# State space stage: inputs of 12 of 16 states formed on TensorE, and the C products divided between GpSimd and VectorE

### What does this kernel compute?

```python
dA = jnp.exp(dt[..., None] * A[None, None])
dBx = (dt * uT)[..., None] * Bm[:, :, None, :]
def combine(c1, c2):
    a1, b1 = c1
    a2, b2 = c2
    return (a2 * a1, a2 * b1 + b2)
_, hstates = jax.lax.associative_scan(combine, (dA, dBx), axis=1)
y = jnp.einsum('blin,bln->bli', hstates, Cm) + D * uT
y = y * jax.nn.silu(gate)
return jnp.einsum('bli,hi->blh', y, out_proj_w)
```

### What does the change do?

States are handled in eight pairs (duos) per block. For duos 0 and 4, VectorE forms both scan inputs in one instruction of 1024 elements. For the other six, `dt * u` is transposed once per block on TensorE (`turn`), ScalarE copies it out, and four matmuls with 256 columns each multiply it with diagonal matrices that hold B; the scans read the result from PSUM. GpSimd builds these matrices once per batch row. The decays move to SBUF with three buffers of a duo each, and `h` and `hc` have two buffers of a duo each. The C product of a duo is one instruction of 1024 elements, on VectorE for duo 3 and on GpSimd for the others. The hardware loops become unrolled code. The second half of `w_in` is loaded again for each batch row, as `h` and `hc` lie in its place. `res` lies in the place of the diagonal matrices.

```diff
+DUOS = NSTATE // 2
+OWN = (0, 4)
+DIAG = tuple(j for j in range(DUOS) if j not in OWN)
+MINE = (3,)
@@ -85,12 +92,14 @@
         eps = s.sb("eps", [P, 1])
         pause = s.sb("pause", [P, 1])
         x_sb = s.sb("xT", [P, KD, SEQ])
-        res = s.sb("res", [P, TB, D])
         u = s.sb("u", [P, NBLK, SEQ])
         gate = s.sb("gate", [P, NBLK, SEQ])
         dt = s.sb("dt", [P, NBLK, SEQ])
-        bc_all = s.sb("bc_all", [P, BC, SEQ])
+        c_all, b_own = s.sb("c_all", [P, NSTATE, SEQ]), s.sb("b_own", [P, 2 * len(OWN), SEQ])
+        diag = s.sb("diag", [P, TB, len(DIAG), P, 2])
         work = s.sb("work", [P, 8, SEQ])
+        dtu, dtuT = s.sb("dtu", [P, 2, SEQ]), s.sb("dtuT", [P, 2, TB, P])
+        bT = s.sb("bT", [P, TB, NSTATE])
         stats = s.sb("stats", [P, TB, 6])
         mv = s.sb("mv", [P, TB, 2])
@@ -98,37 +107,67 @@
         conv_acc = [work[:, 6, :], work[:, 7, :]]
         e_sp, ln_sp, ser_sp = [work[:, 0:2, :], work[:, 6:8, :]], work[:, 2:4, :], work[:, 4:6, :]
-        low, bc_rows = bc_all[:, BC - 1, :], bc_all[0:BC, NSTATE - 1, :]
-        dtu = work[:, 0, :]
-        dbx = [work[:, 1, :], work[:, 2, :]]
-        h = [work[:, 4, :], work[:, 5, :]]
-        hc = [work[:, 6, :], work[:, 7, :]]
+        low, bc_rows = c_all[:, NSTATE - 1, :], c_all[0:BC, NSTATE - 2, :]
+        decay, dbx_own = [work[:, 2 * i:2 * i + 2, :] for i in range(3)], work[:, 6:8, :]
+        h, hc = ([w_in_sb[:, k, INNER:].rearrange("p (a n) -> p a n", a=2) for k in ks] for ks in ((0, 1), (2, 3)))
+        res = diag[:, :, :, :, :].rearrange("p a j n i -> p (a j n i)")[:, 0:TB * D].rearrange("p (t n) -> p t n", t=TB)
         proj = s.ps("proj", [P, 2, BANK])
-        decay = s.ps("decay", [P, 4, BANK])
+        dbx_ps = s.ps("dbx", [P, 2, TB, P, 2])
         y_ps = s.ps("y", [P, 2, BANK])
...
+            def turn(n):
+                b, blk = n // NBLK, n % NBLK
+                out = bank(b, "turn", blk)
+                pe.wait_ge(dtu_ready, n + 1)
+                for t in range(TB):
+                    mm = pe.transpose(out[:, t * P:(t + 1) * P], dtu[:, n % 2, t * P:(t + 1) * P], id_sb[:, :])
+                mm.then_inc(proj_full, 1)
+            def inputs(g):
+                b, blk, j, n = parts(g)
+                i = rank_pe[g]
+                if i >= 2:
+                    pe.wait_ge(h_ready, 2 * on_pe[i - 2] + 2)
+                if j == DIAG[0]:
+                    pe.wait_ge(turned, n + 1)
+                    if blk == 0:
+                        pe.wait_ge(diag_ready, TB * (b + 1))
+                for t in range(TB):
+                    mm = pe.matmul(dbx_ps[:, i % 2, t, :, :].rearrange("p n a -> p (n a)"), dtuT[:, n % 2, t, :],
+                                   diag[:, t, DIAG.index(j), :, :].rearrange("p n a -> p (n a)"), start=True, stop=True)
+                mm.then_inc(dbx_ready, 1)
+            def sums(g):
+                b, blk, j, n = parts(g)
+                if j == 0 and n >= 2:
+                    pe.wait_ge(y_taken, n - 1)
+                multiplied(pe, g)
+                for i in range(2):
+                    mm = pe.matmul(y_ps[:, n % 2, :], id_sb[:, :], hc[g % 2][:, i, :], start=(j == 0 and i == 0),
+                                   stop=(j == DUOS - 1 and i == 1))
+                mm.then_inc(hc_summed, 1)
...
+                turn(NBLK * b)
+                start = NBLK * DUOS * b
+                mine_pe = [g for g in on_pe if g // (NBLK * DUOS) == b]
+                inputs(mine_pe[0])
+                inputs(mine_pe[1])
+                for g in range(start, start + NBLK * DUOS):
+                    blk, j = parts(g)[1:3]
+                    if j == 4 and blk + 1 < NBLK:
+                        turn(NBLK * b + blk + 1)
+                    if g in mine_pe and mine_pe.index(g) + 2 < len(mine_pe):
+                        inputs(mine_pe[mine_pe.index(g) + 2])
+                    if g > start:
+                        sums(g - 1)
+                sums(start + NBLK * DUOS - 1)
...
-                def decays(blk, first):
-                    for n in range(NSTATE):
-                        if not (first and n < 4):
-                            act.wait_ge(h_ready, (NBLK * b + blk) * NSTATE + n - 3)
-                        act.activation(decay[:, n % 4, :], pick(dt, blk), ACT.Exp,
-                                       scale=a_sb[:, bass.ds(blk * NSTATE + n, 1)]).then_inc(decay_ready, 1)
...
+                def turned_out(n):
+                    act.copy(dtuT[:, n % 2, :, :], filled(act, b, "turn", n % NBLK).rearrange("p (t n) -> p t n", t=TB)).then_inc(turned, 1)
+                turned_out(NBLK * b)
+                for g in range(NBLK * DUOS * b, NBLK * DUOS * (b + 1)):
+                    blk, j, n = parts(g)[1:]
+                    if g % (NBLK * DUOS) >= 3:
+                        act.wait_ge(h_ready, 2 * (g - 2))
+                    for i in range(2):
+                        c = blk * NSTATE + 2 * j + i
+                        act.activation(decay[g % 3][:, i, :], dt[:, blk, :], ACT.Exp, scale=a_sb[:, c:c + 1]).then_inc(decay_ready, 1)
+                    if j == 4 and blk + 1 < NBLK:
+                        if n >= 1:
+                            act.wait_ge(dbx_ready, len(DIAG) * n)
+                        turned_out(n + 1)
...
+        def product(eng, g):
+            b, blk, j, n = parts(g)
+            eng.wait_ge(h_ready, 2 * g + 2)
+            if g >= 2:
+                eng.wait_ge(hc_summed, g - 1)
+            if blk == 0:
+                sem = c_in[j // 2]
+                eng.wait_ge(sem, 16 * (1 if j < 6 else 3) * (b + 1))
+            return eng.tensor_tensor(hc[g % 2], h[g % 2], c_all[:, 2 * j:2 * j + 2, :], ALU.mult)
...
+            for b in range(BATCH):
+                pool.wait_ge(bT_ready, b + 1)
+                pool.wait_ge(small_in, 6 * 16)
+                if b:
+                    pool.wait_ge(stored, 16 * b)
+                for t in range(TB):
+                    for lo, hi in ((1, 4), (5, 8)):
+                        first, shape = DIAG.index(lo), [P, hi - lo, P, 2]
+                        ins = pool.tensor_tensor(diag[:, t, first:first + hi - lo, :, :],
+                                                 id_sb[:, :].unsqueeze(1).unsqueeze(3).broadcast_to(shape),
+                                                 bT[:, t, 2 * lo:2 * hi].rearrange("p (j i) -> p j i", i=2).unsqueeze(2).broadcast_to(shape), ALU.mult)
+                    ins.then_inc(diag_ready, 1)
+                for g in others:
+                    if g // (NBLK * DUOS) == b:
+                        product(pool, g).then_inc(hc_pool, 1)
...
+            def dt_u(n):
+                b, blk = n // NBLK, n % NBLK
+                if n >= 2:
+                    dve.wait_ge(proj_full, at((n - 2) // NBLK, "turn", (n - 2) % NBLK) + 1)
+                    dve.wait_ge(own_ready, len(OWN) * (n - 1))
+                dve.tensor_tensor(dtu[:, n % 2, :], dt[:, blk, :], u[:, blk, :], ALU.mult).then_inc(dtu_ready, 1)
+            def own_inputs(g):
+                b, blk, j, n = parts(g)
+                i = OWN.index(j)
+                dve.wait_ge(dtu_ready, n + 1)
+                dve.wait_ge(own_in, len(OWN) * 16 * (b + 1))
+                if n or i:
+                    before = g - (OWN[i] - OWN[i - 1] if i else DUOS - OWN[-1] + OWN[0])
+                    dve.wait_ge(h_ready, 2 * before + 2)
+                dve.tensor_tensor(dbx_own, dtu[:, n % 2, :].unsqueeze(1).broadcast_to([P, 2, SEQ]), b_own[:, 2 * i:2 * i + 2, :],
+                                  ALU.mult).then_inc(own_ready, 1)
+            def scan(g):
+                b, blk, j, n = parts(g)
+                if g >= 2:
+                    multiplied(dve, g - 2)
+                if j in OWN:
+                    dve.wait_ge(own_ready, len(OWN) * n + OWN.index(j) + 1)
+                    sources = [dbx_own[:, i, :] for i in range(2)]
+                else:
+                    i = rank_pe[g]
+                    dve.wait_ge(dbx_ready, i + 1)
+                    sources = [dbx_ps[:, i % 2, :, :, k].rearrange("p t n -> p (t n)") for k in range(2)]
+                for i in range(2):
+                    dve.wait_ge(decay_ready, 2 * g + i + 1)
+                    dve.tensor_tensor_scan(h[g % 2][:, i, :], decay[g % 3][:, i, :], sources[i], 0.0, ALU.mult, ALU.add).then_inc(h_ready, 1)
+            def finish(n):
+                b, blk = n // NBLK, n % NBLK
+                dve.wait_ge(hc_summed, DUOS * (n + 1))
+                dve.scalar_tensor_tensor(out=u[:, blk, :], in0=u[:, blk, :], scalar=d_sb[:, blk:blk + 1],
+                                         in1=y_ps[:, n % 2, :], op0=ALU.mult, op1=ALU.add).then_inc(y_taken, 1)
+                dve.wait_ge(y_taken, n + 1)
+                dve.tensor_tensor(gate[:, blk, :], u[:, blk, :], gate[:, blk, :], ALU.mult).then_inc(y_done, 1)
...
-                def b_product(blk, n, first):
-                    if n < NSTATE:
```

(140 more changed lines are left out.)

146 lines of the change are left out of this document (47 added, 99 removed).

### Where does the old version spend its time?

How to read it: one execution, slowest core, us unless ns; L and a number is a source line. 1 busy time by engine, 2 the same in 40 slices (tenths; PEclk the granted TensorE clock), 3 DMA queues, 4 the chain that set the end, 5 groups by cost and what they waited for, 6 DMA issues and landing times. The chain is left out here.

```text
span 5041.4 us, 43038 instructions
## 1 busy us (share of the span) xinstructions
PE 4187.6 (83%) x13575; PEld 1888.0 (37%) x13575; DVE 2757.3 (55%) x3938; ACT 1573.2 (31%) x2843; POOL 1492.4 (30%) x930
## 2 busy tenths in 40 slices
PE   7668668668666999999999999996798599899554
PEld 2113113113112444444444444443555356444222
DVE  6995995995994444444454444442100222466665
ACT  4334333333431333333333333332122011455311
POOL 1770770771672232223222222221232001000000
PEclk9889889789888999999999999998799799899777
DMA  3002002001002111111011100103533200100200
GB/s 153 0 0 92 0 0 84 8 0 80 4 0 91 41 41 45 34 45 45 31 35 55 38 31 31 43 27 116 153 64 66 119 34 8 62 20 9 120 33 17
DMA packets 57139, 236.37 MB, mean 47 GB/s; under 512 B 8400, under 2 KB 10192, under 8 KB 42128
## 3 DMA queue, kind: packets, MB, share of 16 engines
q1 hardware_dynamic: 48240, 213.81, 11.7%
q0 software_dynamic: 8736, 20.45, 2.3%
HBM read 189.67 MB, written 44.56 MB: 46 GB/s over the span
## 5 line engine op out<-in xcount | busy, mean ns | idle before, releaser
L319 POOL TENSOR_TENSOR ssm_work<-ssm_work,ssm_bc_all 128x512 f32<-128x512 f32 x512 | 811.3, 1585 | 734.1 <-DVE ssm_work L406 642.0
L229 PE MATMUL ssm_y<-ssm_work,ssm_id 128*128 128x512 f32 x1024 | 704.9, 806 | 384.7 <-POOL ssm_work L319 383.5
L817 POOL TENSOR_TENSOR lat_prob<-lat_prob,lat_inv 128x1024 f32<-128x1024 f32 x256 | 479.5, 1894 | 1346.1 <-DVE lat_inv L853 1346.1
L406 DVE TENSOR_TENSOR_SCAN ssm_work<-ssm_decay,ssm_work 128x512 f32<-128x512 f32 x512 | 622.6, 1216 | 3.9
L298 ACT ACTIVATE ssm_decay<-ssm_dt,ssm_a 128x512 f32 (+1 forms) x512 | 352.9, 691 | 694.4 <-DVE ssm_work L406 694.4
L229 PEld LDWEIGHTS ssm_y<-ssm_work,ssm_id 128*128 128x128 f32 x1024 | 191.8, 234 | 897.8 <-POOL ssm_work L319 741.4
L666 PE MATMUL lat_proj<-lat_probT,lat_kv 128*128 128x512 f32 x1024 | 453.0, 595 | 0.0
L859 DVE COPY lat_probT<-lat_turned 128x512 f32<-128x512 f32 x256 | 176.8, 691 | 466.2 <-PE lat_turned L702 466.2
L756 ACT ACTIVATE lat_prob<-lat_score,lat_nmax 128x1024 f32<-128x1024 f32 x256 | 285.4, 1115 | 449.3 <-DVE lat_nmax L848 449.1
L848 DVE TENSOR_REDUCE lat_nmax<-lat_score 128x1 f32<-128x1024 f32 x256 | 301.4, 1219 | 137.2 <-PE lat_score L690 137.2
L391 DVE TENSOR_TENSOR ssm_work<-ssm_work,ssm_bc_all 128x512 f32<-128x512 f32 x512 | 361.7, 712 | 18.1 <-DVE ssm_work L406 1.9
(11 more groups left out here) (302 smaller groups left out, 5200.8 us busy)
## 6 DMA issues: line engine op xcount, KB each, us to landing
ssm_bc_all<-bc_rows SPq DMA_DIRECT2D x32, 1024.0 KB, 11.4
lat_w_query<-in_lat_query SPq DMA_DIRECT2D x32, 512.0 KB, 3.2
lat_w_rank<-in_lat_rank SPq DMA_DIRECT2D x32, 448.0 KB, 3.3
lat_w_wide<-in_lat_wide SPq DMA_DIRECT2D x32, 384.0 KB, 3.0
lat_fold_o<-folds SPq DMA_DIRECT2D x24, 512.0 KB, 3.6
moe_up_w<-in_moe_up SPq DMA_DIRECT2D x8, 1408.0 KB, 19.2
rou_route<-in_route SPq DMA_DIRECT2D x8, 1024.0 KB, 15.3
lat_w_fold<-in_lat_fold SPq DMA_DIRECT2D x8, 640.0 KB, 4.7
```

Source lines behind the costliest of these rows:

```text
L229: pe.matmul(pick(y_ps, blk % 2), id_sb[:, :], hc[n % 2], start=(n == 0), stop=(n == NSTATE - 1)).then_inc(hc_summed, 1)
L319: pool.tensor_tensor(hc[n % 2], h[n % 2], bc_all[:, NSTATE + n, :], ALU.mult).then_inc(hc_ready, 1)
L406: dve.tensor_tensor_scan(h[n % 2], decay[:, n % 4, :], dbx[n % 2], 0.0, ALU.mult, ALU.add).then_inc(h_ready, 1)
L817: pool.tensor_tensor(prob[:, q % 2, h, :], prob[:, q % 2, h, :], inv[:, q, h:h + 1].broadcast_to([P, CTX]), ALU.mult).then_inc(scaled, 1)
```

### How long did it take before?

| quantity | value |
|---|---|
| median of 3 runs | 5038.63 us (5038.05 to 5045.51) |
| the profiled execution | 5043.18 us, its span 5041.4 us |
| mean granted TensorE clock | 0.913 of full speed |
| TensorE matmul busy | 4187.6 us (83%) |
| VectorE busy | 2757.3 us (55%) |
| ScalarE busy | 1573.2 us (31%) |
| GpSimd busy | 1492.4 us (30%) |

### What was predicted before the run?

VectorE was taken to bound the scans, with blocks falling from 33.4 to 27.5 us. 32 blocks times 5.9 us is 189 us, minus 12 us of added work, so 5038.6 - 177 = 4862 us, range 4800 to 4950.

### Faster or slower?

New time over old: 0.9725, so faster.

The change took the kernel from 5039.76 us (median, 4 runs) to 4901.15 us (4898.31 to 4905.14, 4 runs). The ratio is 0.9725, with a 95% interval of 0.9713 to 0.9737, so 139 us less. The profiled execution has a span of 4896.9 us and a mean granted clock of 0.947.

What follows compares the result with a forecast made beforehand.

Steps and rivals of the forecast that it cites:

- VectorE bounds the scans before, all of it on the path: Inside the scans before the change: VectorE busy 97.35 of 100 us; row 0's 267 us, 33.4 a block, all on the path.
- VectorE's own work would be 25.3 us, 26 at the usual density: VectorE per block afterwards: scans 19.5 us, three 1024-element instructions 3.7, `dt * u` and finishing 2.1; 26 at present density.
- A scan with its input in PSUM costs what it cost: Scans on VectorE: input in PSUM and decay in SBUF was taken to cost the same as now, 1.216 us.
- `dt * u` and the two finishing operations at 0.71 us each: VectorE's remaining small operations in each block, put at 2.1 us together.
- TensorE would be as loaded as VectorE, 26 us a block, and the two would wait for each other: TensorE per block: sums 14.2 us, input matmuls 10.7, transposition about 1; clock near 1.00; with waits, a block takes 27.5 us.
- The 1.5 us a block that the prediction allowed for waits: VectorE and TensorE, evenly loaded, wait for each other now and then, so a block is 27.5 us instead of 26.
- GpSimd's seven products fit: GpSimd per block: seven products of 1024 elements at 2 to 3 us each, 14 to 21 us, fit.
- 12 us for work ahead of the scans, with the diagonals built where GpSimd is idle: Before each row's scans: transpositions and first inputs add 3 us a batch row; diagonals are built while GpSimd is idle.
- The sum: Whole kernel: 32 blocks times 5.9 us is 189 us, minus 12 us, so 5038.6 - 177 = 4862 us.
- The chain foreseen for the slower side: Inputs, GpSimd products and sums through two buffers: 3.9 us a duo, 35 us a block, 5100 us; slower had chance 0.06.

Runs made afterwards that it cites:

- the two edits: Against the changed kernel: GpSimd's products cut to 64 tokens (4838.73 us); ScalarE's copy after duo 6's decays instead of duo 4's (4854.56 us); both 4758.52 us.

### Why was the prediction right, and where its steps missed?

The main cause of the measured outcome: the change takes six of eight pairs of input products off VectorE, which bounds the scans, and lets the scans read these inputs from PSUM, where GpSimd's products do not hold them up. A block of 16 scans takes 28.4 us instead of 33.4 us. VectorE was busy for 97.35 of 100 us before, so nothing but less work or shorter instructions on VectorE could have given more than 0.9 us of these 5.0; no run put the input products back on VectorE alone. That the PSUM part is necessary was shown: with the same matmuls and the same VectorE instructions but the six duos' scans reading a tensor in SBUF, their mean went from 1200 to 1987 ns, 300 us in all, and the kernel took 5196 us, more than before the change. The median of these scans stayed at 1206 ns in row 0, so it is the meeting with GpSimd's products that costs, and not the place by itself.

- *VectorE bounds the scans before, all of it on the path.* This held: the scans got 160 us shorter in four rows of the batch, and the span followed with 144.5 us, after a loss of 15 us ahead of the scans.
- *VectorE's own work would be 25.3 us, 26 at the usual density.* Too high. It is busy for 93.69% of 28.4 us, 26.6 us, and 108/32 = 3.4 us of that is standing still, so its work is 23.2 us. With GpSimd's products cut and ScalarE's copy later it was busy for 86.30 of 90 us, which is 23.3 us of a block of 24.3. The pair of scans of one duo, when nothing holds it up, takes 2.30 to 2.34 us where the prediction counted 2.43, as scans in a row overlap by about 0.1 us.
- *A scan with its input in PSUM costs what it cost.* This held, at 1195 ns median against 1216. But the same sentence should have been asked of the scans of duos 0 and 4, whose decay moved from PSUM to SBUF. This is the step that failed: the prediction priced all 16 scans and the three products of 1024 elements at their free duration. With GpSimd's products cut to 64 tokens, the scans with two SBUF inputs went from 1673 to 1212 ns and the input products from 1894 to 1205 ns, and the kernel from 4901 to 4839 us. In the timeline, the one that starts second waits for the other to end. The Trainium skill says this in "SBUF — State Buffer", section "SBUF: two separate sides": VectorE with two SBUF inputs and GpSimd reading SBUF share a port pair that is an exclusive lock for the whole instruction. The trace agrees, with 2.63 against 1.20 us for one input product, and the PSUM scans that meet the same products at 1.15 to 1.16 us each are its counter-proof.
- *The trace of before had it in sight.* GpSimd's products of 512 tokens had a minimum of 1263 ns and a median of 1768 ns: most began behind one of VectorE's B products, and waited for it. The prediction took `dt * u` and the two finishing operations at 0.71 us each, which is the B product's mean. Two of these three came second, behind a product of GpSimd:

```profile
...
L397 DVE TENSOR_TENSOR ssm_work<-ssm_dt,ssm_u 128x512 f32 x28 | 46.4, 1656 | 4.6 <-DVE ssm_work L406 4.6
...
L383 DVE TENSOR_TENSOR ssm_gate<-ssm_u,ssm_gate x28 | 36.9, 1317 | 3.4
...
```

  `dt * u` took 1656 ns and the product with the gate 1317 ns, against 0.69 us each in the same trace when GpSimd was idle. After the change they take 957 and 692 ns. So about 1.1 us a block of the gain (36.2 us in 32 blocks, the first of each row included) come from where GpSimd's products fall, and not from work taken off VectorE.
- *TensorE would be as loaded as VectorE, 26 us a block, and the two would wait for each other.* Half right. Its clock did rise to 1.00 inside the scans. Its work is 24.3 us a block, seen where it was the limit: the prediction took 0.89 us a matmul from the projections of the whole stage, while 40 us of dense work before the change, with TensorE busy for 38.36 us and 45 matmuls, give 0.85 us, and with it 23.9 us without the transposition. The 1.5 us a block that the prediction allowed for waits (27.5 instead of 26) came out as 1.8 us a block of VectorE idle, but it named no wait. It was chiefly ScalarE's copy of the transposed `dt * u`, queued in front of the decays while TensorE worked for 11.0 us on what stood ahead of the transposition. With that copy queued two duos later, and TensorE's work as it was, the kernel took 4854.6 us. TensorE's load as such did not set the block: with half of the identity matmuls left out the time stayed at 4898.7 us. That run does not price TensorE's part in the stall, as its clock fell to 0.51 in that stretch and the stretch stayed at 11.4 us.
- *GpSimd's seven products fit.* In time they do, at 2.48 us each or 17.4 us a block. They cost by meeting VectorE. One of eight on VectorE is worth its place: with all eight on GpSimd the kernel took 4931.7 us.
- *12 us for work ahead of the scans, with the diagonals built where GpSimd is idle.* It was 15 us. GpSimd is idle there, but VectorE is not, as GpSimd's and VectorE's timelines of row 0 show:

```profile
...
68.52 16.70 POOL L410 TENSOR_TENSOR ssm_diag<-ssm_id,ssm_bT 128x768 f32<-128x768 f32 x8 [68.08 <-ACT ssm_bT L359]
...
```

```profile
...
77.40 1.68 DVE L488 TENSOR_SCALAR ssm_work<-ssm_work 128x1024 f32<-128x1024 f32 x1 [1.62 <-ACT ssm_work L344]
79.11 2.37 DVE L489 TENSOR_TENSOR ssm_work<-ssm_work 128x1024 f32<-128x1024 f32 x1
...
89.54 0.69 DVE L488 TENSOR_SCALAR ssm_work<-ssm_work 128x1024 f32<-128x1024 f32 x1
90.26 1.23 DVE L489 TENSOR_TENSOR ssm_work<-ssm_work 128x1024 f32<-128x1024 f32 x1
...
```

  A product with two SBUF inputs takes 2.37 instead of 1.23 us beside the building of the diagonals, and an instruction with one SBUF input and a scalar (L488) is held up too, 1.68 instead of 0.69 us. That this makes up the difference was read from the trace and not tried.
- *The sum*, 27.5 us a block and 4862 us, came near 28.4 us and 4901 us because the work was over-counted by 2.8 us a block and the standing still of 3.4 us was not counted at all. The range held on the strength of two errors of opposite sign, which is luck. The chain foreseen for the slower side, with the clock at 0.83 and GpSimd's products at 3.5 us, did not come: they took 2.48 us on average. Its 35 us a block also held 4 us of finishing work for which it gave no rows, as eight duos at 3.9 us are 31 us.

### What carries over to other kernels?

Before an instruction of VectorE is priced, look at where its inputs lie and at what GpSimd is doing then. In these runs a scan with one input in PSUM ran free beside GpSimd's products (1200 ns), and one with both in SBUF took up to 3353 ns, 2.1 us more than the median of its kind, where a product takes 2.36 us. Moving buffers between PSUM and SBUF to make room changes that price even if nothing else about the instruction changes. Where a rare copy is put in an in-order queue among frequent short jobs, place it where its input is already there. And expect stalls that hide each other to add up only when all are gone: the two edits took off 62 and 47 us alone and 143 us together.

### What did the runs show of the hardware?

- A scan that reads every second float32 of a PSUM tile (`dbx_ps`, two states interleaved) takes 1195 ns, no longer than one from contiguous SBUF (1212 ns).
- GpSimd's product of 1024 elements per partition takes 2.36 us by its median in row 0 where one of 512 took 1.26 us at the least and 1.77 us by the median.
- The granted clock of TensorE over 100 us inside the scans was 0.83 on average before, a mix of its two levels of 1.2 and 2.4 GHz, and 1.00 after, the upper level throughout.
- With half of the sums left out, the clock granted to TensorE was 0.51 from 224 to 228 us of row 0, after the engine had stood idle for 3.30 us, and eight records of 256 columns took 3.78 us instead of 1.99.
- VectorE's `tensor_scalar` of 1024 elements from SBUF to SBUF, with one tensor as input, took 1.68 us beside a product of GpSimd and 0.69 us when GpSimd was idle.
